# A distance layer on a 2048-node graph: from single chunks to pairs of chunks

### What does this kernel compute?

```python
def _L1_gnn_ref(x, adj):
    mask = adj > 0
    logs = jax.vmap(lambda xi: _logmap(x, xi))(x)     # all 2048 x 2048 pairs of nodes
    v = jnp.sum(jnp.where(mask[..., None], logs, 0.0), axis=1)
    return _expmap(v, x)

def _logmap(y, x):
    u = _mobius_add(-x, y)
    un = jnp.clip(jnp.linalg.norm(u, axis=-1, keepdims=True), EPS, 1.0 - 1e-05)
    return 2.0 / _lambda_x(x) * jnp.arctanh(un) * (u / un)
...
h = jnp.maximum(_layernorm(x, axis=-1), 0.0)
x = x + _L1_gnn_ref(h, adj)
```

### Which lines change?

GpSimd, ScalarE's logarithms and roots, the subtraction and the weight take two chunks (128x1024) in one instruction; the Gram product, the three operations of VectorE behind it, the Relu, the lower mask and the sums stay by chunk, and a step of the loops is a pair of chunks (17 pairs). The subtraction is VectorE's for odd pairs and the last one, just ahead of the weight, and GpSimd's for the others. VectorE does the lower masks of both chunks of a pair one after the other. Weights lie three pairs behind, lower masks four, sums five. GpSimd's part of the last pair (product and upper mask) goes to VectorE. The rings get sizes of their own, four to eight chunks.

```diff
-R = 6
-W_LAG, LO_LAG, SUM_LAG = 4, 6, 7
+R = {"dist": 8, "prod": 4, "inv_s": 8, "atn": 4, "w": 4, "w_up": 6, "w_lo": 4}
+LOG_LAG, W_LAG, LO_LAG, SUM_LAG = 2, 3, 4, 5
...
+NB = NCH // 2
+BATCHES = [CHUNKS[2 * b] + CHUNKS[2 * b + 1] for b in range(NB)]
+
+
+def on_vector(b):
+
+    return b % 2 == 1 or b == NB - 1
...
-SUB_V = 4
-LATE = 3
-
-
-def on_vector(b):
-
-    return b % SUB_V == SUB_V - 1 or b >= NCH - LATE + 1
...
+        def one(n, c):
+
+            return rings[n][:, c % R[n] * CH:(c % R[n] + 1) * CH]
+
+        def two(n, b):
+
+            r = 2 * b % R[n]
+            return rings[n][:, r * CH:(r + 2) * CH]
...
-            for c in range(NCH + W_LAG):
-                if c < NCH:
-                    pool.wait_ge(S["invs_ready"], c + 1)
-                    nc.gpsimd.tensor_tensor(ring["dist"][c % R], ring["dist"][c % R], ring["inv_s"][c % R],
-                                            ALU.mult).then_inc(S["un_ready"], 1)
-                if W_LAG <= c < NCH - LATE + W_LAG:
-                    b = c - W_LAG
+            for p in range(1, NB + W_LAG):
+                b = p - 1
+                if b < NB - 1:
+                    pool.wait_ge(S["invs_ready"], b + 1)
+                    nc.gpsimd.tensor_tensor(two("dist", b), two("dist", b), two("inv_s", b), ALU.mult)\
+                        .then_inc(S["un_ready"], 1)
+                b = p - LOG_LAG
+                if 0 <= b < NB and not on_vector(b):
+                    pool.wait_ge(S["ln_ready"], b + 1)
+                    nc.gpsimd.tensor_tensor(two("atn", b), two("atn", b), two("dist", b), ALU.subtract)\
+                        .then_inc(S["atn_ready"], 1)
+                b = p - W_LAG
+                if 0 <= b < NB - 1:
                     pool.wait_ge(S["w_ready"], b + 1)
-                    if b >= R:
-                        pool.wait_ge(S["sum1_done"], b - R + 1)
-                    for s, n, j, i in runs(CHUNKS[b], True):
-                        nc.gpsimd.tensor_tensor(ring["w_up"][b % R][:, s * P:(s + n) * P],
-                                                ring["w"][b % R][:, s * P:(s + n) * P],
+                    if b >= R["w_up"] // 2:
+                        pool.wait_ge(S["sum1_done"], 2 * b + 2 - R["w_up"])
+                    for s, n, j, i in runs(BATCHES[b], True):
+                        nc.gpsimd.tensor_tensor(two("w_up", b)[:, s * P:(s + n) * P], two("w", b)[:, s * P:(s + n) * P],
                                                 mask8[:, j, i * P:(i + n) * P], ALU.mult).then_inc(S["wup_ready"], 1)
-                if 1 <= c <= NCH and not on_vector(c - 1):
-                    b = c - 1
-                    pool.wait_ge(S["ln_ready"], b + 1)
-                    nc.gpsimd.tensor_tensor(ring["atn"][b % R], ring["atn"][b % R], ring["dist"][b % R],
-                                            ALU.subtract).then_inc(S["atn_ready"], 1)
...
-            def inverse_root(c, slot):
-
-                act.wait_ge(S["p_ready"], c + 1)
-                nc.scalar.activation(ring["prod"][slot], ring["prod"][slot], ACT.Ln, bias=eps_col[:, 0:1])\
+            def inverse_root(b, k):
+
+                act.wait_ge(S["p_ready"], 2 * b + 2)
+                nc.scalar.activation(two("prod", k), two("prod", k), ACT.Ln, bias=eps_col[:, 0:1])\
                     .then_inc(S["lift_ready"], 1)
-                act.wait_ge(S["lift_ready"], c + 1)
-                nc.scalar.activation(ring["inv_s"][slot], ring["prod"][slot], ACT.Exp,
-                                     scale=-0.5).then_inc(S["invs_ready"], 1)
-
-            def log_plus(b, slot):
+                act.wait_ge(S["lift_ready"], b + 1)
+                nc.scalar.activation(two("inv_s", k), two("prod", k), ACT.Exp, scale=-0.5)\
+                    .then_inc(S["invs_ready"], 1)
+
+            def log_plus(b, k):

                 act.wait_ge(S["un_ready"], b + 1)
-                nc.scalar.activation(ring["atn"][slot], ring["dist"][slot], ACT.Ln, bias=half_col[:, 1:2])\
+                nc.scalar.activation(two("atn", k), two("dist", k), ACT.Ln, bias=half_col[:, 1:2])\
                     .then_inc(S["lift2_ready"], 1)

-            def log_minus(b, slot):
+            def log_minus(b, k):

                 act.wait_ge(S["lift2_ready"], b + 1)
-                nc.scalar.activation(ring["dist"][slot], ring["dist"][slot], ACT.Ln, bias=half_col[:, 1:2],
-                                     scale=-1.0).then_inc(S["ln_ready"], 1)
-
-            def distance(c, slot):
+                nc.scalar.activation(two("dist", k), two("dist", k), ACT.Ln, bias=half_col[:, 1:2], scale=-1.0)\
+                    .then_inc(S["ln_ready"], 1)
+
+            def distance(c, k):

                 act.wait_ge(S["diff_ready"], c + 1)
-                nc.scalar.activation(ring["dist"][slot], ring["dist"][slot], ACT.Relu)\
-                    .then_inc(S["dist_ready"], 1)
+                nc.scalar.activation(one("dist", k), one("dist", k), ACT.Relu).then_inc(S["dist_ready"], 1)
+
+            def pair(p, k):
+
+                distance(2 * p, 2 * k)
+                act.wait_ge(S["w_ready"], p - 3)
+                log_plus(p - LOG_LAG, (k - LOG_LAG) % 4)
+                log_minus(p - LOG_LAG, (k - LOG_LAG) % 4)
+                distance(2 * p + 1, 2 * k + 1)
+                inverse_root(p, k)

             act.wait_ge(S["eps_set"], 1)
-            for c in range(R):
-                if c >= 1:
-                    inverse_root(c - 1, c - 1)
-                if c >= 2:
-                    log_plus(c - 2, c - 2)
-                distance(c, c)
-                if c >= 2:
-                    log_minus(c - 2, c - 2)
-            with act.Fori(R, NCH - NCH % R, R) as c0:
-                for k in range(R):
-                    act.wait_ge(S["w_ready"], c0 + (k - R + 1))
-                    inverse_root(c0 + (k - 1), (k - 1) % R)
-                    log_plus(c0 + (k - 2), (k - 2) % R)
-                    distance(c0 + k, k)
-                    log_minus(c0 + (k - 2), (k - 2) % R)
-            for c in range(NCH - NCH % R, NCH + 2):
-                if c < NCH:
-                    act.wait_ge(S["w_ready"], c - R + 1)
-                if c <= NCH:
-                    inverse_root(c - 1, (c - 1) % R)
-                log_plus(c - 2, (c - 2) % R)
-                if c < NCH:
-                    distance(c, c % R)
-                log_minus(c - 2, (c - 2) % R)
+            for p in range(4):
+                distance(2 * p, 2 * p)
+                if p >= LOG_LAG:
+                    log_plus(p - LOG_LAG, p - LOG_LAG)
+                    log_minus(p - LOG_LAG, p - LOG_LAG)
+                distance(2 * p + 1, 2 * p + 1)
+                inverse_root(p, p)
+            with act.Fori(4, NB - NB % 4, 4) as p0:
+                for k in range(4):
+                    pair(p0 + k, k)
+            for p in range(NB - NB % 4, NB):
+                pair(p, p % 4)
+            for p in range(NB, NB + LOG_LAG):
+                act.wait_ge(S["w_ready"], p - 3)
+                log_plus(p - LOG_LAG, (p - LOG_LAG) % 4)
+                log_minus(p - LOG_LAG, (p - LOG_LAG) % 4)
...
+            gram(1)
             pe.wait_ge(S["brow_set"], 2)
-            for c in range(NCH + SUM_LAG):
-                if c + 1 < NCH:
-                    gram(c + 1)
-                if c >= SUM_LAG:
-                    b = c - SUM_LAG
-                    if b < NCH - LATE:
-                        pe.wait_ge(S["wup_ready"], wup_count[b + 1])
-                    else:
-                        pe.wait_ge(S["wup_late"], b - NCH + LATE + 1)
-                    for s, k, j, i in runs(CHUNKS[b], True):
-                        while k:
-                            m = min(k, TC - i % TC)
-                            last = add_to(i, m, feat[:, j, :], ring["w_up"][b % R][:, s * P:(s + m) * P])
-                            s, k, i = s + m, k - m, i + m
-                    pe.wait_ge(S["wlo_ready"], b + 1)
-                    for s, (j, i) in enumerate(CHUNKS[b]):
-                        if i != j:
-                            last = add_to(j, 1, feat[:, i, :], ring["w_lo"][b % R][:, s * P:(s + 1) * P])
-                    last.then_inc(S["sum1_done"], 1)
-                if W_LAG <= c < NCH + W_LAG:
-                    b = c - W_LAG
-                    pe.wait_ge(S["w_ready"], b + 1)
-                    if b >= 2:
-                        pe.wait_ge(S["wlo_ready"], b - 1)
-                    last = None
-                    for s, (j, i) in enumerate(CHUNKS[b]):
-                        if i != j:
-                            last = nc.tensor.transpose(ps[:, 2 + b % 2, s * P:(s + 1) * P],
-                                                       ring["w"][b % R][:, s * P:(s + 1) * P], idf[:, :])
-                    if last is None:
-                        pe.sem_inc(S["wt_ready"], 1)
-                    else:
-                        last.then_inc(S["wt_ready"], 1)
+            def sums(c):
+
```

(155 more changed lines are left out.)

### What does the profiler show before the change?

How to read it: one execution, slowest core, us unless ns; L and a number is a source line. 1 busy time by engine, 2 the same in 40 slices (tenths; PEclk the granted TensorE clock), 3 DMA queues, 4 the chain that set the end, 5 groups by cost and what they waited for, 6 DMA issues and landing times.

```text
span 571.4 us, 5972 instructions
## 1 busy us (share of the span) xinstructions
PE 436.7 (76%) x2190; PEld 206.2 (36%) x2195; DVE 394.6 (69%) x562; ACT 282.4 (49%) x365; POOL 185.6 (32%) x153
## 2 busy tenths in 40 slices
PE   0568889999999996688888798671070499999977
PEld 0221222233333335234555455461060213222667
DVE  6778786231101055599999999987959998677645
ACT  2285665612222113686777686733149694645110
POOL 6530554500000003388998988930100000000000
PEclk9985899999999997759889988996595689999979
DMA  8991000000000000000000000000000000000001
GB/s 304 418 422 79 2 0 1 0 1 0 1 0 1 0 1 0 1 2 0 1 0 1 0 1 1 0 1 1 0 1 0 0 0 1 2 1 1 1 0 38
DMA packets 7483, 18.35 MB, mean 32 GB/s; under 512 B 5281, under 2 KB 5409, under 8 KB 5409
## 3 DMA queue, kind: packets, MB, share of 16 engines
q1 hardware_dynamic: 6480, 17.83, 7.9%
q10 hardware_dynamic: 976, 0.17, 0.2%
HBM read 17.47 MB, written 0.52 MB: 31 GB/s over the span
## 4 chain that ended last, share of the span: by engine, by line
PE 45%; DVE 29%; POOL 16%; ACT 4%; issue 4%; DMA 1%; another core or an unknown queue 0%; ACTq 0%; POOLq 0%; DVEq 0%
PE ps L577 20%; POOL big L251 7%; DVE big L1150 6%; POOL big L243 5%; PE ps L839 4%; POOL big L257 4%; PE ps L781 4%; DVE rowmax L941 3%; DVE ps L1180 2%; PE ps L547 2%; PE ps L785 2%; PE ps L503 2%; PE ps L772 2%; PE ps L537 2%; DVE big L1072 1%
## 5 line engine op out<-in xcount | busy, mean ns | idle before, releaser
L577 PE MATMUL ps<-big,ht 128*64 128x512 f32 x384 | 84.3, 594 | 0.0
L677 PE MATMUL ps<-big,feat 128*66 128x128 f32 (+3 forms) x368 | 64.1, 325 | 0.0
L677 PEld LDWEIGHTS ps<-big,feat 128*66 128x66 f32 x368 | 46.2, 144 | 27.1 <-issue 20.0
L243 POOL TENSOR_TENSOR big<-big 128x512 f32<-128x512 f32 x34 | 44.4, 1306 | 26.0 <-ACT big L369 26.0
L960 DVE TENSOR_TENSOR ht<-ps,st 128x512 f32<-128x512 f32 x6 | 4.1, 692 | 69.6 <-PE ps L590 69.6
L666 PE MATMUL ps<-big 128*128 128x512 f32 (+3 forms) x92 | 46.7, 617 | 7.0 <-DVE big L1076 6.5
L503 PE MATMUL ps<-idf,feat 128*64 128x128 f32 (+1 forms) x64 | 11.9, 349 | 52.5 <-DVE feat L892 25.6
L439 ACT ACTIVATE big<-ps,st 128x1024 f32<-128x1024 f32 x32 | 35.6, 1114 | 29.2 <-PE ps L772 29.2
L251 POOL TENSOR_TENSOR big<-big,mask 128x512 f32<-128x512 f32 (+3 forms) x39 | 49.2, 1270 | 0.0
L1072 DVE TENSOR_TENSOR big<-big 128x512 f32<-128x512 f32 x34 | 47.0, 1382 | 0.3
L1180 DVE SCALAR_TENSOR_TENSOR ps<-big,st 128x1024 f32<-128x1024 f32 x32 | 41.3, 1293 | 7.8 <-ACT big L439 7.0
(11 more groups left out here) (233 smaller groups left out, 805.5 us busy)
## 6 DMA issues: line engine op xcount, KB each, us to landing
big<-in_adj_t SPq DMA_DIRECT2D x16, 1024.0 KB, 21.0
xs<-in_x SPq DMA_DIRECT2D x1, 512.0 KB, 4.6
out<-xs SPq DMA_DIRECT2D x4, 128.0 KB, 2.0
idf<-in_ident ACTq DMA_DIRECT2D x1, 64.0 KB, 3.2
w_sb<-in_w ACTq DMA_DIRECT2D x1, 32.0 KB, 10.7
bias_sb<-in_bias ACTq DMA_DIRECT2D x1, 32.0 KB, 12.6
sel_sb<-in_sel ACTq DMA_DIRECT2D x1, 2.0 KB, 4.3
wkq<-in_w_k ACTq DMA_DIRECT2D x1, 2.0 KB, 3.9
```

What stands on the lines that cost most here:

```text
L243: nc.gpsimd.tensor_tensor(ring["dist"][c % R], ring["dist"][c % R], ring["inv_s"][c % R], ALU.mult).then_inc(S["un_ready"], 1)
L577: last = nc.tensor.matmul(ps[h * D:(h + 1) * D, 6 + n % 2, :], src, attn[:, j, c * CH:(c + 1) * CH], start=(j == 0), stop=(j == T - 1))
L677: return nc.tensor.matmul(ps[0:AUG, bank, (i % TC) * P:(i % TC + k) * P], src, w, start=first, stop=True, skip_group_check=True)
```

### What were the times without the change?

| | |
|---|---|
| time, median of 3 runs | 572.18 us (571.08 to 574.67) |
| the profiled execution | 573.41 us, span 571.4 us |
| busy: PE, DVE | 436.7 us (76%), 394.6 us (69%) |
| busy: ACT, POOL | 282.4 us (49%), 185.6 us (32%) |
| mean granted TensorE clock | 0.889 |
| GpSimd's products of the second layer (three lines) | 44.4, 49.2 and 32.8 us |
| VectorE's weight products | 47.0 us in 34 instructions, 1382 ns each |

### Did it help?

Run time went down by 1.3%.

The changed kernel takes 563.96 us (median of 4 runs, 563.2 to 564.84); the kernel before, timed beside it, 571.63 us (567.5 to 574.67). The ratio is 0.9871 with a 95% interval of 0.9827 to 0.9915: about 7.7 us faster. The traces' spans differ by 10.0 us, 571.4 against 561.4: the profiled execution of before, a slow one, lay 1.8 us over the median, and that of after 0.8 us under its own.

The account below looks back on a forecast made before the run. VectorE was taken to bound the second layer: per pair 5.1 other work, 1.83 products and 1.3 waiting make 8.2 us against 8.67, gaining 6.5 us over about 14 pairs; start and end cancel. Forecast 565.5 us, range 556 to 577.

Parts of the forecast that it names:

- the losses before and behind it: Start and end of the second layer: about 3 us saved at the start, about as much lost at the end.
- the forecast's first step: Second layer: VectorE sets the pace, its SBUF-only products standing behind GpSimd's current instruction for about 0.75 us each.
- the fewer and wider products: VectorE per pair: one 1024-column weight and half a subtraction, meeting GpSimd 1.5 times instead of 2.5.
- The sum per pair: VectorE's time per pair of chunks in the second layer: 8.2 us after the change, 8.67 before.
- some 0.9 us a meeting that is 1.3: VectorE's waiting behind GpSimd: 1.5 meetings per pair at some 0.9 us, 1.3 us per pair.
- VectorE's fixed work: VectorE's work per pair other than weights and subtractions: 5.1 us.
- products at 1.83: VectorE's one weight and half a subtraction per pair, at 1.22 us each when nothing blocks them: 1.83 us.
- 0.45 for each of 14 pairs: Gain in the second layer's full pairs: 0.45 us for each of about 14, 6.5 us in all.
- The ceiling by TensorE: TensorE as next limit: sums, Gram products and transposes 132.6 us, 7.8 per pair, so at most 12 us come back.
- fewer waits on ScalarE save about 3 us: Start of the second layer: fewer waits on ScalarE gain about 3 us.
- The last pair's longer chain and the deeper lag: End of the second layer: these two cost about the 3 us that the start saves.
- The way to the other side: Each meeting costs the rest of a double-length GpSimd instruction, 1.6 us: 9.3 per pair, about 581 us; slower by over 1%: 0.16.

### Why was the prediction right in the total and where its terms were wrong?

The forecast was 565.5 us in a range of 556 to 577; 563.96 us was measured, a ratio of 0.9871 (0.9827 to 0.9915). The total was right, but in part by luck: the gain between the multiplies of chunk 6 and chunk 33 was almost three times what was forecast, and the losses before and behind it, put at nothing in sum, came to 8.5 us.

**The main cause.** VectorE's products with all operands in SBUF (the weights and some of the subtractions) stand behind GpSimd's instructions much less. Between the multiplies of chunk 6 and chunk 33 they waited 29.1 us before and 6.2 us after (count times mean duration above the unblocked 0.69 or 1.22 us), and that stretch fell from 116.8 to 98.2 us. That such waits set VectorE's pace was the forecast's first step, and it held. The Trainium skill states the rule in "SBUF — State Buffer", section "SBUF: two separate sides": an instruction of VectorE with two inputs in SBUF contends with one of GpSimd that reads SBUF, and whichever starts first holds the other off for its whole length. The traces agree: 0.69 us alone, 1.50 us in the mean beside GpSimd, and 0.67 us beside GpSimd where one operand lay in PSUM.

**Where the gain comes from.** Two things, in about equal parts. The forecast knew one of them, the fewer and wider products; the order of the instructions, where most of the fall of the waits comes from, had no term in it. The new order: with every instruction of GpSimd and VectorE split back to single chunks, and the order of pairs and ScalarE's wide instructions kept, 40 products waited 11.5 us and the stretch took 106.8 us. That is 17.6 of the 22.9 us of waits, and 10.0 of the 18.6 us gained, since five products more and some idle time cost the rest. In that order VectorE's subtraction and weight of an odd pair follow the last multiply closely, while ScalarE still makes 1/s for 2.2 us and GpSimd waits for it. In an even pair GpSimd has the subtraction too and no such gap, and there a weight still waited 1.0 us in the mean. With the same wide products moved 2 us later the waits rose to 21.4 us and the kernel took 601.6 us, part of that by waiting for Gram products.

The width: it gave the other 8.6 us of the stretch. 5.3 us of it are waits, because a wide weight that has begun keeps GpSimd's next product out; with VectorE's products alone split, GpSimd's wide product went between the halves, and the kernel took 579.55 us. Another 3.1 us are the products' own time, 20 at 1.22 us in place of 40 at 0.69. Over the whole kernel the order without the width left a ratio of 0.9963 (0.9936 to 0.999), since start and end of the layer cost the same with it (22.6 and 22.8 us); the width brings the rest. Which parts of the new order count, the lags, the deeper rings, ScalarE's wide logarithms or the paired lower masks, wasn't separated.

**The share of the subtraction is a small part.** With all but the last on GpSimd the kernel took 565.39 us, 0.988 of before against 0.9871: 13 products waited 16.4 us, but VectorE had 8.6 us less of its own products to do, and the stretch took 101.8 us, 3.6 more than with the change. In the old order, half of the subtractions on VectorE made 582.28 us, 1.0167 of before.

**The sum per pair.** 8.2 us were forecast for a pair of chunks and 7.28 measured. The term that failed is the waiting: "some 0.9 us a meeting that is 1.3"; it measured 6.2 us on 13.5 pairs, 0.46 per pair. It let each of the 1.5 products of a pair meet an instruction of GpSimd, but the meetings are locked to the order: subtractions waited 0.05 us and weights 0.45 us in the mean. VectorE's fixed work was put at 5.1 us and is 64.7 / 13.5 = 4.8 (4.7 before the change; the forecast took a weight before at 1.43 us in the mean, and in this stretch it was 1.50); products at 1.83 were right (24.5 / 13.5 = 1.81), and 0.2 us of idle time had no term. So 18.6 us were gained in this stretch where 0.45 for each of 14 pairs, 6.5 in all, were forecast.

**The ceiling by TensorE.** The forecast summed TensorE's busy time in the layer to 132.6 us, 7.8 per pair, "so more than 12 us can't come back". That was wrong. The sum covers the whole layer, its start at the lower of TensorE's two clocks included (granted 0.50 from 245 to 255 us in both traces, 1.2 GHz). In the stretch after the change TensorE was busy for 84.7 of 98.2 us, 6.3 per pair.

**The start.** That "fewer waits on ScalarE save about 3 us" was wrong: the time from the first operation to the multiply of chunk 6 rose by 0.5 us. VectorE waited there for Gram products, 1.57 us before each of several chunks: only one short operation of VectorE stands between the multiply that frees a PSUM bank and the next need of it, and TensorE's granted clock was 0.50. Timeline of VectorE after (the operation behind a Gram product, then a multiply and the one short operation):

```profile
242.51 0.75 DVE L1070 SCALAR_TENSOR_TENSOR big<-big,st,ps 128x512 f32<-128x512 f32 x1 [1.57 <-PE ps L674]
243.17 0.68 DVE L1084 SCALAR_TENSOR_TENSOR big<-big,ps 128x512 f32<-128x512 f32 x1
243.77 0.68 DVE L1078 SCALAR_TENSOR_TENSOR big<-big,ps 128x512 f32<-128x512 f32 x1
246.02 0.75 DVE L1070 SCALAR_TENSOR_TENSOR big<-big,st,ps 128x512 f32<-128x512 f32 x1 [1.57 <-PE ps L674]
```

**The end.** The last pair's longer chain and the deeper lag were priced at about 3 us; from the last multiply to the read of the sums they cost 5.5 us (23.1 against 17.6). Three pairs of weights and more lower masks are left to do then, and VectorE's products meet GpSimd's last masks. The time after the layer also grew by 2.4 us, which wasn't foreseen. The products of the third layer's features took 3.58 us on the chain before and 6.74 us after; the granted clock in them was 0.98 and 0.50, after transposes at 0.50 in both. Timeline of TensorE, before:

```profile
413.19 3.62 PE L503 MATMUL ps<-idf,feat 128*64 128x128 f32 x16 [25.64 <-DVE feat L892]
416.60 3.77 PE L729 MATMUL ps<-w_sb,ht 128*128 128x66 f32 x32
```

and after:

```profile
400.78 3.62 PE L511 MATMUL ps<-idf,feat 128*64 128x128 f32 x16 [25.64 <-DVE feat L912]
404.19 6.93 PE L749 MATMUL ps<-w_sb,ht 128*128 128x66 f32 x32
```

The instructions and the idle time ahead of them are the same; the clock rose later. Why it did is open, and it isn't shown to come from the change: in the five other kernels measured here the time after the layer was 181.2 to 186.3 us, with 3.7 to 6.9 us for these products, and two of those with the new order had 183.5 and 184.1 us, as before (183.8).

**The way to the other side.** As the strongest case against itself the forecast named a wait for the rest of a GpSimd instruction of twice the length at each meeting, 1.6 us and 581 us in all. The mechanism is real: with the products 2 us later they waited 1.0 us each. In the place that the change gives them they waited 0.3 us each in the mean.

### What carries over to other kernels?

Where VectorE and GpSimd both work from SBUF, put VectorE's products of two SBUF inputs together at a point where GpSimd waits for something anyhow, and make each wide enough that nothing gets in between. Count the waits by the durations of one instruction against its unblocked duration, since a blocked instruction counts as busy; moving a share of the work between the two engines gained nothing here in either order. A total that comes out right doesn't vouch for its terms: cut both traces at common marks and compare stretch by stretch, the start and the end too.

### What was not expected of the hardware?

GpSimd can go between two neighbouring products of VectorE: with split weights the second half stood 2.16 us behind a product that had become ready 0.2 us before it. And GpSimd is held in turn: its product of 1024 columns took 2.37 us unblocked and 2.88 us where VectorE's weight was under way, while it counted as busy.
